# Three reorderings in a two-layer Perceiver kernel: hU_lo ahead of the put matrix, first gather ahead of the last d_lo, context lead between the fourth and fifth heads

### What does this kernel compute?

```
# layer 0, cross attention: 128 queries, 2048 context rows, 16 heads of 32, 4 batches
q, k, v = split(norm(x) @ Wq.T + bq), split(ctx @ Wk.T + bk), split(ctx @ Wv.T + bv)
scores = where(mask == 0, -inf, einsum(q, k) / sqrt(32))
x += merge(softmax(scores) @ v) @ Wo.T + bo
# ... self attention, expert layer of 16, mean-context mix, gated linear attention ...
# layer 1, feed-forward: one shared expert of 2048, 15 routed of 1024, top 3
shared = gelu(n @ sW1 + sb1) @ sW2 + sb2
gated = one_hot(topk(softmax(n @ gW + gb), 3)) * weights
x = n + shared + sum_e gated[..., e] * (gelu(n @ rW1[e] + rb1[e]) @ rW2[e] + rb2[e])
```

### What does the change do?

Three orders of instructions change; no arithmetic is added or left out. In the routed loop VectorE writes `hU_lo` of the next unit before it waits for the scatter and writes `put`. GpSimd issues the first two gathers of routed rows ahead of the d_lo of the last shared piece. In cross attention the leading products of the next half's first key block move from before the last weigh to between the fourth and the fifth head; ScalarE writes their c_hi before the first exp, and keys_rest comes ahead of the last weigh.

```diff
@@ GpSimd, shared pieces
+                if n == PIECES - 2:
+                    pool.wait_ge(put_ready, 1)
+                    gather_rows(0, 0)
+                    gather_rows(1, 1)
                 if n + 1 < PIECES:
                     rest_down(n + 1)
...
-                if n == PIECES - 2:
-                    pool.wait_ge(put_ready, 1)
-                    gather_rows(0, 0)
-                    gather_rows(1, 1)
@@ ScalarE, batch()
+                    if ahead:
+                        act.wait_ge(v_ready, NH * b + n0 + NBLK - 1)
+                        context(b, n0 + NBLK)
                     exp_row(half, 0)
                     for h in range(HH):
...
-                        if ahead and h in (HPC, HPC + 1):
-                            context(b, n0 + NBLK + h - HPC)
+                        if ahead and h == HPC + 1:
+                            context(b, n0 + NBLK + 1)
@@ VectorE, routed loop
             weights_rest(0, 0)
+            hidden_rest(0, 0)
             with dve.Fori(0, pairs) as i:
-                hidden_rest(i, 0)
                 unit_rest(i, 0)
                 weights_rest(i, 1)
                 hidden_rest(i, 1)
...
                 unit_rest(i, 1)
                 weights_rest(i + 1, 0)
+                hidden_rest(i + 1, 0)
                 dve.wait_ge(scattered, 2 * i + 2)
                 put_unit(2 * i + 3, 1)
-            hidden_rest(pairs, 0)
             unit_rest(pairs, 0)
@@ TensorE, batch()
                         if h + 1 < NQ:
                             scores(half, 1, h + 1)
+                        elif ahead and h + 1 == NQ:
+
+                            pe.wait_ge(scores_masked, NQ * H * b + NQ * HH * (half + 1) - HPC + 1)
+                            keys_lead(b, n0 + NBLK)
+                    if ahead:
+                        keys_rest(b, n0 + NBLK)
+                    weigh(half, HH - 1)
                     if ahead:
                         pe.wait_ge(scores_masked, NQ * H * b + NQ * HH * (half + 1))
-                        keys_lead(b, n0 + NBLK)
-                    weigh(half, HH - 1)
-                    if ahead:
-                        keys_rest(b, n0 + NBLK)
                         keys(b, n0 + NBLK + 1)
```

### Where does the old version spend its time?

One profiled execution on the slowest core, in us unless ns is written; L12 is line 12 of the kernel. 1 busy time (PEld: TensorE's weight loads), 2 busy tenths in 40 slices (PEclk: granted clock), 3 DMA queues, 4 the chain that ended last, 5 costly groups with the idle time before them and its releaser, 6 DMA issues.

```text
span 1535.7 us, 27191 instructions
## 1 busy us (share of the span) xinstructions
PE 1397.8 (91%) x10666; PEld 1119.8 (73%) x10666; DVE 816.4 (53%) x1762; ACT 654.3 (43%) x1120; POOL 378.7 (25%) x272
## 2 busy tenths in 40 slices
PE   6989999999999999998886899688799899999998
PEld 4969788797879888796444478433577688888886
DVE  3674666556574676556366555627343254545443
ACT  3363544536363454536035234212144364546453
POOL 3313031221313122140242266300067500000000
PEclk9999999999999999999997899789879999999999
DMA  6211111021202121013211211200403287777771
GB/s 208 79 40 59 56 57 56 30 82 56 71 15 71 42 83 56 29 56 132 96 58 56 110 55 55 110 0 0 111 28 111 77 306 275 287 290 289 284 264 62
DMA packets 28939, 161.30 MB, mean 105 GB/s; under 512 B 8481, under 2 KB 8657, under 8 KB 20514
## 3 DMA queue, kind: packets, MB, share of 16 engines
q1 hardware_dynamic: 26770, 154.53, 28.0%
q0 software_dynamic: 2064, 5.29, 1.0%
HBM read 157.66 MB, written 2.14 MB: 104 GB/s over the span
## 4 chain that ended last, share of the span: by engine, by line
PE 41%; DVE 7%; POOL 2%; ACT 1%; issue 1%; DMA 1%; DVEq 0%; ACTq 0%; POOLq 0%
PE ps L1473 19%; PE ps L1501 16%; PE ps L1893 2%; PE ps L1480 1%; DVE arena L1334 1%; DVE stats L960 1%; PE ps L1866 1%; DMA arena<-xn_rows,arena 1%; DVE amax L1190 0%; DVE hU_lo L1448 0%; DVE arena L1181 0%; POOL slot_rows L642 0%; DVE arena L1202 0%; PE ps L1591 0%; PE ps L1698 0%
## 5 line engine op out<-in xcount | busy, mean ns | idle before, releaser
L513 POOL TENSOR_TENSOR c_lo<-xn,c_hi 128x1024 fp32r<-128x1024 f32 x64 | 156.8, 2452 | 500.1 <-ACT c_hi L695 500.1
L1473 PE MATMUL ps<-arena 128*128 128x128 f32 (+4 forms) x1680 | 218.1, 306 | 8.7 <-DVE arena L1181 4.2
L1473 PEld LDWEIGHTS ps<-arena 128*128 128x128 f32 (+3 forms) x1680 | 177.1, 182 | 44.2 <-issue 25.2
L1501 PE MATMUL ps<-wv_hi,c_hi 128*128 128x256 f32 x512 | 149.9, 293 | 5.0 <-issue 5.0
L1591 PE MATMUL ps<-ident,arena 128*128 128x128 f32 x1024 | 136.6, 280 | 18.6 <-ACT arena L712 12.4
L1501 PE MATMUL ps<-wv_lo,c_hi 128*128 128x256 f32 x512 | 146.6, 286 | 0.0
L1501 PE MATMUL ps<-wv_hi,c_lo 128*128 128x256 f32 x512 | 146.5, 286 | 0.0
L1591 PEld LDWEIGHTS ps<-ident,arena 128*128 128x128 f32 x1024 | 109.5, 141 | 49.1 <-issue 14.7
L712 ACT ACTIVATE arena<-arena,negm 128x2048 f32<-128x2048 f32 x64 | 127.9, 1999 | 34.1 <-DVE negm L1074 34.1
L1064 DVE CUSTOM_DVE_ANT_0 arena<-ps,arena,mx 128x512 f32<-128x512 f32 x192 | 135.4, 747 | 7.0 <-issue 7.0
L1027 DVE SCALAR_TENSOR_TENSOR kt_lo<-ps,b_k,kt_hi 128x256 fp32r<-128x256 f32 x128 | 56.0, 479 | 150.3 <-ACT kt_hi L703 150.3
(11 more groups left out here) (283 smaller groups left out, 2697.9 us busy)
## 6 DMA issues: line engine op xcount, KB each, us to landing
arena<-in_m SPq DMA_DIRECT2D x42, 2048.0 KB, 7.9
xn<-in_ctx SPq DMA_DIRECT2D x64, 512.0 KB, 3.5
arena<-in_w SPq DMA_DIRECT2D x8, 1024.0 KB, 6.9
arena<-in_mask SPq DMA_DIRECT2D x4, 1024.0 KB, 4.4
arena<-in_wqkv SPq DMA_DIRECT2D x1, 3072.0 KB, 13.1
arena<-in_wm SPq DMA_DIRECT2D x1, 2048.0 KB, 7.9
x<-in_x SPq DMA_DIRECT2D x4, 256.0 KB, 3.6
arena<-in_wq SPq DMA_DIRECT2D x1, 1024.0 KB, 7.9
```

What stands on the lines that cost most here:

```text
L513: nc.gpsimd.tensor_tensor(c_lo[:, n % 2, :, :], cx[n % 2], c_hi[:, n % 2, :, :].bitcast(F32), ALU.subtract)\
L1473: return nc.tensor.matmul(out, lhsT, rhs, start=(k == 0), stop=(k == n - 1))
L1501: ins = nc.tensor.matmul(out, x_(k), y_(k), start=start and k == 0 and i == 0, stop=stop and k == chunks - 1 and i == 2)
```

### How long did it take before?

| what | value |
|---|---|
| median of 3 runs | 1537.09 us (1534.82 to 1537.99) |
| the profiled execution | 1537.72 us, span 1535.7 us |
| TensorE busy | 1397.8 us, 91% |
| VectorE busy | 816.4 us, 53% |
| ScalarE busy | 654.3 us, 43% |
| GpSimd busy | 378.7 us, 25% |
| routed loop (1223 to 1527 us) | TensorE 288.7 of 304 us busy, 257 GB/s |
| second cross-attention batch (207 to 370 us) | TensorE 153.0 of 163 us busy |

### What was predicted before the run?

TensorE was taken to bound every stage touched (92 to 95% busy). Gains of 13 + 3.8 + 12.6 = 29 us off 1537, less a little friction, gave 1510 us, range 1504 to 1522.

### What happened to the run time?

Change in run time: -2.3%.

The kernel after takes 1499.8 us (median of 4 runs, 1498.08 to 1503.63), beside 1535.95 us for the kernel before: ratio 0.9767, 95% interval 0.9744 to 0.9789. The two profiled executions differ by 34.1 us in span (1535.7 and 1501.6).

The account below looks back on a forecast made before the run.

Parts of the forecast that it names:

- friction: Whole kernel: an unspecified little taken off the summed 29 us gain to reach the predicted 1510 us.
- Routed loop: Routed loop: writing hU_lo first removes TensorE's nine idle waits of about 1.5 us before down; gain 13 us.
- First gathered rows: Before the routed loop: gather issued at about 1210.9 instead of 1214.77, rows' turn starting near 1219.5; gain 3.8 us.
- Context lead: Cross attention: moved lead matmuls fill waits around the fifth head in seven of eight halves; gain 7 x 1.8 = 12.6 us.
- The held negation: Cross attention: GpSimd's earlier c_lo holds VectorE's negation, costing 1.6 us per half, 11 us together (1519 us); little under even.
- The strongest way to slower: Held negation, weight loads returning the loop's 13 us, masked maxima 1 us longer per half: 1540 us; slower 0.02.

### Why was the prediction wrong in size and right in direction?

The change made the kernel 36 us faster (1535.95 to 1499.8 us), because it took three stalls off TensorE, which bounds all three stages: about 15.9 us in the routed loop, 7.9 us at the loop's entry and 11.6 us in cross attention, by the two traces. The forecast was 27 us faster, 1510 us, with a range down to 1504 us. The direction and the three waits were right. The miss is in two terms that were too small: the loop's, which took recorded idle time for the whole cost of a stall, and the entry's, which also had the wrong mechanism for the gather's time.

The distance from 1510 to 1499.8 us adds up from these: 2.9 us in the loop's term, 4.1 at the entry, 1.0 the other way in cross attention; 2.4 us that the forecast held back from its sum of 29.4 as friction; 1.1 us because the kernel before measured 1535.95 and not 1537 us in this comparison. The last 0.7 us is the difference between medians and single profiled executions (36.2 us between the medians, 34.1 between the profiled ones), less 1.3 us that unchanged code took longer. The busy shares that the prediction starts from, 92 to 95%, are 94 to 95% in cross attention and in the loop, and 88% in the 63 us ahead of the loop, which hold most of the 6.2 us wait.

**Routed loop: 13 us forecast, 15.9 us measured.** VectorE writes hU_lo before it waits for the scatter and builds the put matrix, so TensorE's nine waits for hU_lo go; that held. The step read the stall's cost off the waits: nine times 1.5 us of recorded idle time. The stall costs more. From the last scatter matmul to the second matmul of down it was 2.26 us and is 0.46 us. The profile gives 1.5 us of idle time for it, since matmuls overlap (a new one starts every 0.23 us and is shown as lasting 0.39), and because the first step of a restarted group is slow, 0.34 us instead of 0.24. With only this order of VectorE changed, a pair of units took 29.77 us instead of 31.53, nine times, and the kernel 1521.08 us instead of 1535.48. The granted clock in the loop was 1.00 before and after. Nor did the weight loads fall behind, at 300 GB/s instead of 283.

**First gathered rows: 3.8 us forecast, 7.9 us measured.** This step failed in kind. It took the 8.6 us from the gather's issue to the rows' use as the gather's own latency and moved it 3.9 us earlier. The 8.6 us came from what stood beside it: a 2 MB weight load issued 0.15 us before the gather. With that load held until the first rows had landed, and the gather left where it was, the rows were in use 3.5 us after the issue, and the kernel took 1528.09 us instead of 1535.48. Beside the load the gather's first packets moved 4.2 us after its issue, and 1.7 us after it with the load held; why they start late is open. The change puts the gather 3.4 us ahead of that load, so it shortens the gather as well as advancing it; alone it gave 1527.72 us. The second miss in this term is the clock: the granted clock was 0.50 (1.2 GHz) from 1223.3 to 1226.3 us, behind the 6.2 us idle, and the forecast counted only the idle time. Of the 7.9 us, 6.2 are idle time; another 1.5 is the time from the first turned rows to the second, 4.69 us before and 3.20 after, where the clock and the restart are lost.

The Trainium skill, DMA: Bandwidth & Descriptors, section SWDGE vs HWDGE vs iDMA, says that descriptors made by GpSimd and those of the other queues feed different internal queues of each DMA engine, which takes turns between them. The trace agrees for part of the time: from 1219.0 to 1223.4 us 160 packets of the gathers and 69 of the load moved side by side. In the 4.2 us before that, 75 packets of the load moved and none of the gather, though the gather had been issued, and no run shows whether the gather's packets were waiting in the engines then. The gathers landed in a median of 7.7 us beside the load and 3.8 us ahead of it.

**Context lead: 12.6 us forecast, 11.6 us measured in its stage.** Here the leading products of the next half's first key block move to between the fourth and the fifth head. This step held, if a little high: executions with this stage unchanged took 624.9 to 626.7 us for it, and with it changed 615.1 and 616.2, so about 9 to 11.6 us. The lead fills the 1.55 us wait for the fifth head's exp, the 0.37 us wait before its weigh went as well, and the last weigh follows the key products now ahead of it at once. The recorded idle time of seven halves would give 13.4 us; the lead is a little longer than the first wait (the fifth head's turn starts about 0.5 us after its exp ends), which takes some back. Alone the part made the kernel 1524.45 us.

**The held negation: priced at 11 us, a little under even, and it did not happen.** The fear was that VectorE's negation, which releases the first exp of a half, would be held by GpSimd's earlier c_lo. The argument was one TENSOR_SCALAR of 128 x 512 that took 1.47 us beside a GpSimd subtraction and 0.47 us without. The negation is a TENSOR_SCALAR of 128 x 1, and in all seven halves it took 0.15 us in the middle of a 2.4 us subtraction; with the cross-attention part alone the longest of 32 was 171 ns. That one shape was held and the other not is shown; which difference between the two matters was not tried.

The Trainium skill, SBUF — State Buffer, section Who interferes with whom, says that a VectorE op in a two-port mode and a GpSimd op exclude each other for a whole instruction. The 128 x 512 op agrees: after the change it again took 1.48 us beside a GpSimd subtraction and ended 0.3 us behind it. No run shows whether the 128 x 1 op uses such a mode, so its 0.15 us speaks neither for the rule nor against it.

The strongest way to slower, weight loads falling behind together with a stretched masked maximum, did not occur either: masked maxima took 748 ns on average, 747 before.

### What carries over to other kernels?

When TensorE waits, price the stall by the starts of the matmuls around it and compare with their usual pitch, and add what the granted clock shows behind it; the idle column alone gave 13.3 of 15.9 us in one place and 6.2 of 7.9 us in the other. Before a DMA's latency is taken as its own, look at what was issued on the other queues just before: a small gather behind 2 MB of weights, which were first used some 27 us after they were issued, cost TensorE 5 us of idle time. Holding the load made that stretch 6.6 us shorter, and putting the gather ahead 7.9 us; the two medians, 1528.09 and 1527.72 us, do not differ beyond their noise.

### What was not expected of the hardware?

- The same gather was in use 8.6 us after its issue when a 2 MB load went out 0.15 us before it, and after 3.5 us when that load was held back; its first packets moved 4.2 and 1.7 us after the issue.
- A VectorE TENSOR_SCALAR on 128 x 1 was not held by a GpSimd subtraction in progress (0.15 us, in seven of seven), while one on 128 x 512 was (1.48 instead of 0.47 us).
- Identical instructions after the cross attention took 163.2 to 167.5 us in six executions; in three of them, at 163.2, 165.9 and 167.0 us, the granted clock was 0.93, 0.91 and 0.90. Single traces should not be asked about effects of 2 us across such a stretch.
